# Encoder of a two-layer sequence kernel: ten changes of TensorE's tile shape in a pass instead of fifteen

**Profiler page.** The page is one execution under the profiler, slowest core; times in us unless marked ns, Lnnn a source line. Parts: engine busy times, 40 slices in busy tenths (PEclk is TensorE's granted clock), DMA queues, the critical chain, the costliest instruction groups (busy, mean ns, idle before and its releaser), DMA issues. The chain is left out here.

```text
span 2548.3 us, 66460 instructions
## 1 busy us (share of the span) xinstructions
PE 2245.8 (88%) x28016; PEld 1478.0 (58%) x28016; DVE 1734.2 (68%) x4306; ACT 1082.8 (42%) x2033; POOL 977.8 (38%) x880
## 2 busy tenths in 40 slices
PE   3999999999999999999998699999467776688698
PEld 1566666666666666666665366666255555433465
DVE  2787777777777777777777355555477662377576
ACT  1454444444444444444443233333243332465465
POOL 2255455545554555455455401110222120476211
PEclk9999999999999999999999799999677775799799
DMA  4000000000000000000000000000000000200000
GB/s 155 2 2 2 2 2 2 2 2 2 2 2 1 2 2 14 38 2 2 2 1 2 0 1 1 1 1 1 0 4 4 4 4 3 93 0 1 5 14 17
DMA packets 13928, 25.12 MB, mean 10 GB/s; under 512 B 2240, under 2 KB 10816, under 8 KB 12864
## 3 DMA queue, kind: packets, MB, share of 16 engines
q1 hardware_dynamic: 13632, 20.87, 2.3%
HBM read 18.77 MB, written 2.10 MB: 8 GB/s over the span
## 5 line engine op out<-in xcount | busy, mean ns | idle before, releaser
L753 DVE TENSOR_TENSOR enc_sm<-enc_b_sc,enc_cm 128x2048 f32<-128x2048 f32 x192 | 439.7, 2290 | 156.5 <-PE enc_b_sc L450 156.4
L659 ACT ACTIVATE enc_hid<-enc_b_b,wts_cols 128x512 f32<-128x512 f32 x192 | 132.0, 687 | 254.1 <-PE enc_b_b L570 254.1
L581 PEld LDWEIGHTS enc_b_a<-wts_mats,enc_hid 128*128 128x128 f32 x1536 | 196.0, 193 | 73.3 <-issue 57.9
L465 PE MATMUL enc_b_o<-enc_sm,enc_vx 128*32 128x128 f32 x6144 | 226.7, 277 | 8.4 <-DVE enc_sm L753 8.3
L465 PEld LDWEIGHTS enc_b_o<-enc_sm,enc_vx 128*32 128x32 f32 x6144 | 159.2, 110 | 123.5 <-issue 123.2
L450 PE MATMUL enc_b_sc<-enc_qx,enc_kf 32*128 32x256 f32 x3072 | 220.5, 401 | 2.5 <-DVE enc_sm L753 1.3
L570 PE MATMUL enc_b_b<-enc_h1T,wts_mats 128*128 128x512 f32 x384 | 211.7, 634 | 3.3 <-ACT enc_h1T L702 1.7
L581 PE MATMUL enc_b_a<-wts_mats,enc_hid 128*128 128x128 f32 x1536 | 213.7, 283 | 0.0
L450 PEld LDWEIGHTS enc_b_sc<-enc_qx,enc_kf 32*128 32x128 f32 x3072 | 139.1, 184 | 96.0 <-issue 72.4
L1157 DVE TENSOR_TENSOR moe_hid<-moe_b_v,moe_act 128x512 f32<-128x512 f32 x128 | 88.3, 690 | 147.6 <-ACT moe_act L1077 147.6
L1077 ACT ACTIVATE moe_act<-moe_b_g 128x512 f32<-128x512 f32 x128 | 76.5, 597 | 219.3 <-PE moe_b_v L1032 219.2
(11 more groups left out here) (347 smaller groups left out, 5162.6 us busy)
## 6 DMA issues: line engine op xcount, KB each, us to landing
fir_tz<-in_dlt_long SPq DMA_DIRECT2D x4, 1024.0 KB, 9.0
wts_mats<-in_enc_mats SPq DMA_DIRECT2D x5, 768.0 KB, 9.9
wts_rows<-in_enc_rows SPq DMA_DIRECT2D x6, 448.0 KB, 9.5
top_resid<-in_x SPq DMA_DIRECT2D x8, 256.0 KB, 7.3
wts_mats<-in_moe_up SPq DMA_DIRECT2D x1, 2048.0 KB, 8.7
out_y<-moe_row SPq DMA_DIRECT2D x8, 256.0 KB, 2.3
wts_mats<-in_moe_down SPq DMA_DIRECT2D x1, 1024.0 KB, 10.7
late_up<-in_moe_up SPq DMA_DIRECT2D x1, 576.0 KB, 11.2
```

The source lines that it names most:

```text
L465: ins = pe.matmul(where[r], vx[:, b, t, 8 * f + 2 * r + par, :], sm[:, t % 2, r, 2 * f + par, :], start=(f == 0 and par == 0), stop=(par = ...
L581: ins = pe.matmul(b_a[:, t * D:(t + 1) * D], hid[:, f, t * P:(t + 1) * P], mats[:, layer(it), C_W2 + f * D:C_W2 + (f + 1) * D], start=(f = ...
L659: act.activation(hid[:, f, :], b_b[:, :], ACT.Relu, bias=cols[:, layer(it), K_BF1 + f:K_BF1 + f + 1]).then_inc(hid_ready, 1)
L753: dve.tensor_tensor(sm[:, t % 2, :, :, :], b_sc[:, :, :].rearrange("p r (j i) -> p r j i", j=4), cm[:, :].unsqueeze(1).unsqueeze(1).to_bro ...
```

**Timings so far.**

| what | value |
|---|---|
| time, median of 3 runs | 2546.45 us (2544.63 to 2551.07) |
| profiled execution | 2549.96 us, its span 2548.3 us |
| TensorE matmuls busy in the span | 2245.8 us, 88% |
| VectorE, ScalarE, GpSimd busy in the span | 68%, 42%, 38% |
| encoder stretch from 100 to 1250 us: TensorE, VectorE, ScalarE, GpSimd busy | 1126.75, 893.24, 516.00, 595.79 us |
| granted TensorE clock in that stretch | 1.00 |

**Reference program.**

```python
# x: 16 x 256 x 128 float32; 6 layers, 16 heads of 8, 16 random features per head, MLP of 512
for l in range(6):
    q, k, v = (heads(out @ W[l] + b[l]) for W, b in ((Wq, bq), (Wk, bk), (Wv, bv)))
    # phi(x) = [exp(u - n), exp(-u - n)] / 4,  u = x*8**-.25 @ omega[l],  n = |x*8**-.25|**2 / 2
    Qp, Kp = phi(q), phi(k)
    # causal in chunks of 128: masked scores within the chunk, a running state across chunks
    scores = tril(Qp @ Kp.T)
    num = scores @ v + Qp @ kv_pre
    den = scores.sum(-1) + Qp @ ks_pre
    a = num / (den + 1e-6)
    h1 = layer_norm(out + a @ Wo[l] + bo[l])
    out = layer_norm(h1 + relu(h1 @ W1[l] + bf1[l]) @ W2[l] + bf2[l])
```

**Patch.** TensorE's list in the encoder is put in another order. `scores(i, 1)` moves ahead of the MLP's second `up`, `combine(i, 0)` and `combine(i, 1)` stand together behind `queries(i + 1)`, the two exponent blocks stand together, and so do `combine(i, 2)` and `combine(i, 3)`. The whole array, its 32-row, 64-row and 32-column tilings then change ten times in a pass instead of fifteen. The exponents of the queries go to `b_o0` and `b_o1` instead of `b_a` and `b_b`, with waits to suit: they wait for the copies out of these banks and no longer for the values, and the late combines wait for the `Exp` that reads the banks. ScalarE's and VectorE's lists are put in an order that follows.

```diff
--- before.py
+++ after.py
@@ -457,6 +457,8 @@
                     pe.wait_ge(o_ready, 4 * it + t - 1)
                 if t == 1:
                     pe.wait_ge(st_ready, it + 1)
+                if t >= 2 and valid(it + 1):
+                    pe.wait_ge(f_ready, 4 * it + 3 + t)
                 pe.wait_ge(sm_ready, 4 * it + t + 1)
                 for f in range(2):
                     where = [b_o[t % 2][32 * r:32 * r + 32, f * P:(f + 1) * P] for r in range(4)]
@@ -507,25 +509,26 @@
                                     mats[:, layer(it), C_WV:C_WV + D], start=True, stop=True)
                 ins.then_inc(v_done, 1)
 
-            def exponents(it, lin, sq):
+            def exponents(it, lin, sq, low, high):
                 for lhs, src, first in ((om[:, layer(it), :], lin, True), (osq[:, :], sq, False)):
-                    for half, bank in ((slice(0, 64), b_a), (slice(64, 128), b_b)):
+                    for half, bank in ((slice(0, 64), low), (slice(64, 128), high)):
                         ins = pe.matmul(bank[:, :], lhs[half, :], src[half, :], start=first, stop=not first)
                 ins.then_inc(phi_done, 1)
 
             def query_exponents(it):
                 pe.wait_ge(qsq_ready, it + 1)
+                if it:
+                    pe.wait_ge(o_ready, 4 * it - 2)
+                if it == 0:
+                    pe.wait_ge(om_ready, 3)
+                exponents(it, q, qsq, b_o0, b_o1)
+
+            def key_exponents(it):
+                pe.wait_ge(ksq_ready, it + 1)
                 pe.wait_ge(v_ready, it + 1)
                 if it >= 2:
                     pe.wait_ge(h_ready, it - 1)
-                if it == 0:
-                    pe.wait_ge(om_ready, 3)
-                exponents(it, q, qsq)
-
-            def key_exponents(it):
-                pe.wait_ge(f_ready, 4 * it + 2)
-                pe.wait_ge(ksq_ready, it + 1)
-                exponents(it, k, ksq)
+                exponents(it, k, ksq, b_a, b_b)
 
             def turn_keys(it):
                 pe.wait_ge(f_ready, 4 * it + 4)
@@ -592,28 +595,24 @@
                 if ffn:
                     up(i - 2, 0)
                 if att:
-                    combine(i, 0)
+                    scores(i, 1)
                 if ffn:
                     up(i - 2, 1)
                     down(i - 2, 0)
                     up(i - 2, 2)
-
-                if att:
-                    scores(i, 1)
-                if ffn:
                     down(i - 2, 1)
                     up(i - 2, 3)
                     down(i - 2, 2)
                 if nxt:
                     turn_input(i + 1)
-                if att:
-                    combine(i, 1)
                 if ffn:
                     down(i - 2, 3)
                 if nxt:
                     queries(i + 1)
 
                 if att:
+                    combine(i, 0)
+                    combine(i, 1)
                     scores(i, 2)
                 if nxt:
                     keys(i + 1)
@@ -626,15 +625,12 @@
                     scores(i, 3)
                 if nxt:
                     query_exponents(i + 1)
+                    key_exponents(i + 1)
                 if att:
                     combine(i, 2)
-                if nxt:
-                    key_exponents(i + 1)
-                if att:
                     combine(i, 3)
                 if nxt:
                     scores(i + 1, 0)
-                if nxt:
                     turn_keys(i + 1)
                 if prev:
                     turn_hidden(i - 1)
@@ -681,9 +677,9 @@
                 act.wait_ge(q_ready, it + 1)
                 act.activation(qsq[:, :], q[:, :], ACT.Square).then_inc(qsq_ready, 1)
 
-            def features(it, dst, n):
+            def features(it, dst, n, banks):
                 act.wait_ge(phi_done, 2 * it + n + 1)
-                for f, bank in ((0, b_a), (1, b_b)):
+                for f, bank in enumerate(banks):
                     act.activation(dst[:, it % 2, f, :], bank[:, :], ACT.Exp).then_inc(f_ready, 1)
 
             def parities(it):
@@ -704,17 +700,17 @@
 
             def iteration(i):
                 att, nxt, prev, ffn = valid(i), valid(i + 1), valid(i - 1), valid(i - 2)
+                if prev:
+                    output(i - 1, 2)
                 if ffn:
-                    hidden(i - 2, 0)
-                if att:
-                    output(i, 0)
-                if ffn:
-                    hidden(i - 2, 1)
-                    hidden(i - 2, 2)
-                    hidden(i - 2, 3)
+                    for f in range(FB):
+                        hidden(i - 2, f)
+                if prev:
+                    output(i - 1, 3)
                 if nxt:
                     turned(i + 1)
                 if att:
+                    output(i, 0)
                     output(i, 1)
                 if nxt:
                     key(i + 1)
@@ -722,20 +718,15 @@
                 if i + 2 < ngroups:
                     first.apply(act, i + 2)
                 if nxt:
-                    features(i + 1, qf, 0)
-                if att:
-                    output(i, 2)
-                if nxt:
+                    features(i + 1, qf, 0, b_o)
                     parities(i + 1)
-                    features(i + 1, kf, 1)
+                    features(i + 1, kf, 1, (b_a, b_b))
                 if prev:
                     normed(i - 1)
                 if nxt:
                     turned_keys(i + 1)
                 if prev:
                     turned_hidden(i - 1)
-                if att:
-                    output(i, 3)
 
             first.apply(act, 0)
             act.wait_ge(w.cols_in, 16)
@@ -838,16 +829,17 @@
                 if att:
                     mask(i, 0)
                     state(i)
+                if valid(i - 3):
+                    moments(i - 3, 1, h2, h2_ready, stats2, var2_ready)
                 if i + 2 < ngroups:
                     first.moments(dve, i + 2)
                     first.variance(dve, i + 2)
-                if prev:
-                    normalise(i - 1, 3)
-                if valid(i - 3):
-                    moments(i - 3, 1, h2, h2_ready, stats2, var2_ready)
                 if att:
                     mask(i, 1)
-                    normalise(i, 0)
+                if prev:
+                    normalise(i - 1, 1)
+                    normalise(i - 1, 2)
+                    normalise(i - 1, 3)
                 if ffn:
                     ffn_sum(i - 2)
                 if nxt:
@@ -860,8 +852,6 @@
                     attention_sum(i - 1)
                 if nxt:
                     value(i + 1)
-                if att:
-                    normalise(i, 1)
                 if prev:
                     moments(i - 1, 0, h, h_ready, stats1, var1_ready)
                 if att:
@@ -869,7 +859,7 @@
                 if prev:
                     shifts(i - 1)
                 if att:
-                    normalise(i, 2)
+                    normalise(i, 0)
 
             first.moments(dve, 0)
             first.variance(dve, 0)
```

**Forecast.** The prediction took TensorE's queue to bound the encoder. Five shape changes (0.5 us) plus two lifted waits (0.3) minus new waits (0.25) gave 0.55 us a pass, times 48 is 26 us: 2520 us, between 2502 and 2543 us.

**After the run.** Run time went down by 2.4%.

The changed kernel takes 2484.73 us (median of 4 runs, 2479.63 to 2487.48) against 2545.54 us for the kernel before in the same series. The ratio is 0.976, with a 95% interval of 0.9742 to 0.9778: 61 us less. The forecast was 2520 us with a range of 2502 to 2543 us, so the direction was right and the gain was more than twice what was forecast.

A forecast was written before the change was run, and what follows sets the result against it.

The forecast's parts named there:

- TensorE's list bounds the encoder: Encoder, 100 to 1250 us: TensorE's matmuls busy 1126.75 of 1150 us, VectorE 893 us; shortening TensorE's list shortens the time.
- a change of shape costs about 0.1 us: TensorE's list: each change of tile shape costs about 0.1 us, so removing five saves 0.5 us a pass.
- the exponents lose two waits of 0.16 us each: Queries' exponents stop waiting for the values, keys' exponents for the Exp reading shared banks; together 0.3 us a pass.
- new waits give back 0.25 us a pass: Fourth up behind ScalarE's copy of the shared bank, with only one down between, and late combines: 0.25 us a pass lost.
- the states' old wait for the turned keys: TensorE's states wait for the turned keys, 10.3 us or 0.25 us a pass; forecast to stay.
- The up that was to wait: The fourth up, with one down of 0.94 us behind the third, was to wait for ScalarE's 0.69 us copy.
- the gain is that of a steady pass times 48: Whole encoder: 0.55 us a pass saved, times 48 passes, is 26 us.
- The way to a slower kernel: Three hand-overs bind, 0.3 us each, and a shape change costs only 0.05 us: 0.35 us more a pass, 2563 us; slower 0.08.
- three places: Up behind its relu; last combine behind mask and its reuse of the queries' banks; queries behind the turned input; 0.3 us each.

**Why the forecast had the direction right and the gain too small.**

The kernel takes 61 us less. The main cause is the five changes of tile shape that left each pass, 0.67 us of the 1.11 us by which a pass got shorter (28.09 to 26.98 us); the second is the two waits that left the exponents, about 0.46 us. The 1.11 us are 50 us over the 45 passes behind the first three; 10 us more were gained in the first passes and 2 us at the end.

- That TensorE's list bounds the encoder, so that every microsecond taken from it shows in the time: right. Three variants of the kernel after put three, two and four changes of shape back, by the first half of TensorE's old order, by one combine moved one place, and by a combine and a down cut in halves and alternated. They took 19.9, 12.0 and 25.5 us more, and what they added to a pass (0.33, 0.27, 0.60 us) times 45 is 15, 12 and 27 us; the runs of one kernel lie 3 to 11 us apart.
- That a change of shape costs about 0.1 us: right in kind, too small. Moving one combine one place, with two changes more and nothing else, cost 0.14 us for each; cutting and alternating two blocks, four changes more, cost 0.15 us each; TensorE's first half in its old order, three changes more, cost 0.11 us each. The forecast took the steps into the scores, 1.05 us, and out of them, 1.08 us, over the 0.94 us of a down, and rounded 0.11 and 0.14 us down to 0.1 us for all kinds. The scores are other work than a down, so the second is no price; and the changes into and out of the scores are eight a pass in both kernels, while those into and out of combine fell from eight to four. The second half of the pass with its banks put back cost 0.80 us a pass, and with 0.46 us for its two waits taken off, 0.34 us remain for its two changes. So the five changes are worth 0.33 + 0.34 = 0.67 us a pass, where 0.5 us was forecast.
- That the exponents lose two waits of 0.16 us each: right in which, too small in size. With the wait for the values put back alone the pass is 0.23 us longer, although TensorE's rows show 0.16 us of idle time again. The other, the keys' exponents waiting for the Exp of the queries', was not tried alone. By the steps of the trace it is about 0.23 us, an estimate: the combine ahead of it took 1.24 us before, against 1.01 us for such a block where nothing waits behind it. Together 0.46 us, where 0.3 us was forecast.
- That new waits give back 0.25 us a pass: wrong, and the step that failed most. This was the sum's one term without a row for its size. In the kernel after, TensorE's idle time in the stretch from 100 to 1250 us is 10.48 us, of which 10.5 us in the rows are the states' old wait for the turned keys, so that neither the ups nor the late combines wait. The up that was to wait starts 0.05 us after its bank is read, as before: one down of 0.94 us was already enough cover in the old order, and the rows that the forecast quoted (the copy ends at 643.57, the up starts at 643.62) showed just that.
- That the gain is that of a steady pass times 48: this left out the ends, 12 us in the traces, of which 10.1 us by the third pass. 5.1 us of these are there by the first state product, 23.3 us behind the first matmul in the kernel before and 18.2 us in the kernel after. There the exponents' matmuls take 1.06 us each in the kernel before and 0.59 us, for the most part, in the kernel after, at a granted clock of 1.00 in both by the profile; why is open. The kernel with the old second half has the old list of TensorE in this pass too, but its exponents took 0.59 us and its first state product stood 18.9 us behind its first matmul: 4.4 of the 5.1 us do not come from TensorE's order or the banks. Up to 3.4 us more lie in the granted clock between the first and the third state product: what it lacked of 1.00 adds up to 5.1 us before and 1.7 us after. Whether the new order or chance brought that is not shown.
- The way to a slower kernel, three hand-overs binding for 0.3 us each, did not happen in any of its three places.

The two halves of the pass, each put back alone, cost 0.33 and 0.80 us, together 1.13 us, against 1.11 us: nothing is left for the new lists of ScalarE and VectorE, which both variants kept. The split of the 0.80 us into changes and waits rests on the estimate above. 1.11 us times 45 is 50 us; 12 us at the ends; 62 us in the traces.

**What to carry to other kernels.**

Where TensorE is hardly ever idle, count the changes of tile shape in its list and price one by an experiment that moves one block by one place: it adds no work and no wait, and an order that groups blocks of one shape is worth that price for each change it saves. Price the kind of change that the new order removes; here it was those around combine. A new wait belongs into a forecast only where a row shows that what must be covered is longer than the cover; if the old order had the same pair next to each other without a gap, the deduction is zero. A wait can cost more than its idle row: compare the steps from start to start.

**What the runs showed of the hardware.**

- A change of the array's tile shape cost 0.11 to 0.15 us in float32 as a mean of what three variants put back, mostly changes into and out of combine; with the estimated wait taken off, a fourth gives 0.17 us. No idle time of TensorE stands beside it: its matmul rows stay back to back, and it is seen only in the steps and, behind matmuls of 512 columns, in the next block's first weight load, which stands 0.43 us ahead of its matmul within one shape and level with it across a change.
- The cost adds up about linearly: two changes 0.27 us, four 0.60 us a pass.
- An idle time of 0.16 us in the rows was a loss of 0.23 us a pass for one and the same wait.
- Early in the program the same matmul of 512 columns took 1.06 us in one run and 0.59 us in another, with a granted clock of 1.00 in both profiles.
